# Causal masks of the max pass, contracted over keys

### Which function is being tuned?

```python
Q1, Q2 = (Q[..., :dh], Q[..., dh:])
K1, K2 = (K[..., :dh], K[..., dh:])
causal = jnp.tril(jnp.ones((N, N), jnp.bool_))
A1 = jnp.einsum('bhqd,bhkd->bhqk', Q1, K1) * scaling
A2 = jnp.einsum('bhqd,bhkd->bhqk', Q2, K2) * scaling
A1 = jnp.where(causal, A1, neg_inf)
A2 = jnp.where(causal, A2, neg_inf)
attn = jax.nn.softmax(A1, -1) - lam * jax.nn.softmax(A2, -1)
O = jnp.einsum('bhqk,bhkd->bhqd', attn, V)
```

### What does the change do?

The mask of a block was the sum of two products that contract over queries: identity rows as weights, causal rows as the moving side; the first product covered all 128 key columns, the second the last 64. Now each product contracts over 64 keys: the weights are rows of the transposed causal tile, the moving side is one 64x64 identity, and each product fills its own 64 key columns. Two loads fewer fill the constant tiles.

```diff
--- before.py
+++ after.py
@@ -81,7 +81,7 @@
         ident_bf = sb("ident_bf", [P, P], BF16)
         causal_bf = sb("causal_bf", [P, P], BF16)
         diag_l = sb("diag_l", [P, 2, P], BF16)
-        diag_r = sb("diag_r", [P, 2, P], BF16)
+        diag_r = sb("diag_r", [P, 64], BF16)
         shift_col = sb("shift_col", [P, 1])
         w_rows = sb("w_rows", [P, 8, P])
         w_qkv = sb("w_qkv", [P, 6, P])
@@ -210,10 +210,10 @@
 
                 sp.wait_ge(s_const, 7)
                 for half in range(2):
+                    at = slice(64 * half, 64 * half + 64)
+                    sp.dma_start(diag_r[at, :], ident_bf[0:64, 0:64]).then_inc(s_diag, 16)
                     for part in range(2):
-                        for dst, src in ((diag_l, ident_bf), (diag_r, causal_bf)):
-                            sp.dma_start(dst[64 * half:64 * half + 64, part, :], src[64 * part:64 * part + 64, :])\
-                              .then_inc(s_diag, 16)
+                        sp.dma_start(diag_l[at, part, :], causal_bf[64 * part:64 * part + 64, :]).then_inc(s_diag, 16)
 
             @block.gpsimd
             def _(pool):
@@ -222,10 +222,10 @@
                 nc.gpsimd.memset(causal_bf[:, :], 0.0).then_inc(s_const, 1)
                 nc.gpsimd.memset(shift_col[:, :], 0.5 * LOG_SHIFT * LN2).then_inc(s_const, 1)
                 pool.wait_ge(s_const, 4)
-                for tile, op, fill in ((ident, ALU.not_equal, 1.0), (ident_bf, ALU.not_equal, 1.0),
-                                       (causal_bf, ALU.is_ge, NEG)):
+                for tile, op, fill, sign in ((ident, ALU.not_equal, 1.0, 1), (ident_bf, ALU.not_equal, 1.0, 1),
+                                             (causal_bf, ALU.is_ge, NEG, -1)):
                     nc.gpsimd.affine_select(out=tile[:, :], in_=tile[:, :], compare_op=op, fill=fill, base=0,
-                                            pattern=[[-1, P]], channel_multiplier=1).then_inc(s_const, 1)
+                                            pattern=[[-sign, P]], channel_multiplier=sign).then_inc(s_const, 1)
 
 
                 nc.gpsimd.memset(k_st[:, :, :], 1.0).then_inc(s_kones, 1)
@@ -745,10 +745,10 @@
                         r0, s = rows(p, c)
                         nc.tensor.matmul(bank[:, a * w:(a + 1) * w], q_st[r0:r0 + KR, s, qb * P:w],
                                          k_st[r0:r0 + KR, s, 0:w], start=True, stop=False)
-                        nc.tensor.matmul(bank[:, (a + 1) * w - P:(a + 1) * w], diag_l[r0:r0 + 64, 0, :],
-                                         diag_r[r0:r0 + 64, 0, :], start=False, stop=False)
-                        ins = nc.tensor.matmul(bank[:, (a + 1) * w - 64:(a + 1) * w], diag_l[r0:r0 + 64, 1, :],
-                                               diag_r[r0:r0 + 64, 1, 64:P], start=False, stop=True)
+                        for part in range(2):
+                            k0 = (a + 1) * w - P + 64 * part
+                            ins = nc.tensor.matmul(bank[:, k0:k0 + 64], diag_l[r0:r0 + 64, part, :],
+                                                   diag_r[r0:r0 + 64, :], start=False, stop=(part == 1))
                     ins.then_inc(s_max, 1)
 
                 def max_transpose(at):
@@ -833,7 +833,7 @@
                                 max_transpose(rows_ahead)
 
                 pe.wait_ge(s_zero, 1)
-                pe.wait_ge(s_diag, 16 * 8)
+                pe.wait_ge(s_diag, 16 * 6)
                 for n in range(MAX_AHEAD):
                     for k in range(MT):
                         max_tile((0, n, n), k)
```

### What does the profiler show before the change?

How to read it: one execution, slowest core, us unless ns; L and a number is a source line. 1 busy time by engine, 2 the same in 40 slices (tenths; PEclk the granted TensorE clock), 3 DMA queues, 4 the chain that set the end, 5 groups by cost and what they waited for, 6 DMA issues and landing times. The chain is left out here.

```text
span 885.7 us, 24434 instructions
## 1 busy us (share of the span) xinstructions
PE 692.2 (78%) x7456; PEld 398.3 (45%) x7456; DVE 694.7 (78%) x1787; ACT 553.4 (62%) x1009; POOL 400.9 (45%) x975
## 2 busy tenths in 40 slices
PE   1867299999979989997998997999978655498910
PEld 1434164555544544553554554555532652365610
DVE  6674488889878977886886896889871589688997
ACT  1654127777757776775775775777776455367614
POOL 4454225555545554553554554556556422001143
PEclk9999558999989998998998998999998888699965
DMA  4899931221221121211221122121100000000003
GB/s 125 281 407 406 367 95 42 66 66 50 64 68 44 48 64 45 66 54 38 65 67 46 52 59 68 44 57 55 28 4 2 1 1 0 1 1 0 2 0 95
DMA packets 67658, 67.38 MB, mean 76 GB/s; under 512 B 10017, under 2 KB 58210, under 8 KB 67554
## 3 DMA queue, kind: packets, MB, share of 16 engines
q1 hardware_dynamic: 67554, 65.90, 23.2%
HBM read 33.23 MB, written 31.72 MB: 73 GB/s over the span
## 5 line engine op out<-in xcount | busy, mean ns | idle before, releaser
L907 DVE TENSOR_REDUCE nmax<-psum 128x1 f32<-128x512 f32 (+3 forms) x768 | 410.9, 594 | 76.0 <-PE psum L750 75.2
L878 ACT ACTIVATE probs<-psum 128x512 f32<-128x512 f32 x640 | 353.3, 593 | 152.6 <-PE psum L778 150.9
L683 POOL TENSOR_SCALAR_AFFINE_SELECT probs<-probs 128x256 f32<-128x256 f32 (+1 forms) x448 | 188.9, 442 | 224.8 <-ACT probs L878 224.8
L746 PE MATMUL psum<-k_st,q_st 48*128 48x512 bf16 (+3 forms) x1024 | 261.0, 317 | 20.4 <-DVE psum L957 17.0
L778 PE MATMUL psum<-q_st,k_st 51*128 51x128 bf16 (+3 forms) x1024 | 226.3, 310 | 22.6 <-issue 18.0
L748 PE MATMUL psum<-diag_r,diag_l 64*128 64x128 bf16 x1024 | 210.3, 226 | 0.0
L750 PE MATMUL psum<-diag_r,diag_l 64*128 64x64 bf16 x1024 | 188.0, 194 | 0.0
L796 PE MATMUL psum<-probs,v_aug 128*17 128x512 f32 (+3 forms) x2048 | 184.1, 455 | 0.3 <-POOL probs L683 0.3
L778 PEld LDWEIGHTS psum<-q_st,k_st 51*128 51x128 bf16 x1024 | 68.4, 95 | 144.4 <-ACT probs L878 103.2
L750 PEld LDWEIGHTS psum<-diag_r,diag_l 64*128 64x128 bf16 x1024 | 102.2, 100 | 37.6 <-issue 7.5
L748 PEld LDWEIGHTS psum<-diag_r,diag_l 64*128 64x128 bf16 x1024 | 96.9, 98 | 7.8 <-issue 1.4
(11 more groups left out here) (159 smaller groups left out, 870.6 us busy)
## 6 DMA issues: line engine op xcount, KB each, us to landing
q_st<-q_scratch SPq DMA_DIRECT2D x128, 96.0 KB, 2.3
k_st<-k_scratch SPq DMA_DIRECT2D x128, 96.0 KB, 2.4
q_scratch<-probs SPq DMA_DIRECT2D x16, 384.0 KB, 4.0
k_scratch<-probs SPq DMA_DIRECT2D x16, 384.0 KB, 4.1
v_scratch<-v_out SPq DMA_DIRECT2D x8, 544.0 KB, 5.7
v_aug<-v_scratch SPq DMA_DIRECT2D x64, 68.0 KB, 1.8
q_scratch<-probs SPq DMA_DIRECT2D x16, 256.0 KB, 4.1
k_scratch<-probs SPq DMA_DIRECT2D x16, 256.0 KB, 4.0
```

What stands on the lines that cost most here:

```text
L683: ins = nc.gpsimd.affine_select(out=v, in_=v, compare_op=ALU.is_ge, fill=0.0, base=0, pattern=[[0, v.shape[1]], [1, P]], channel_multiplie ...
L746: nc.tensor.matmul(bank[:, a * w:(a + 1) * w], q_st[r0:r0 + KR, s, qb * P:w], k_st[r0:r0 + KR, s, 0:w], start=True, stop=False)
L878: nc.scalar.activation(probs[:, p % 2, g, j % 2], psum[:, exp_bank(p, j), :], ACT.Exp, scale=SCALE).then_inc(s_prob, 1)
L907: nc.vector.tensor_reduce(nmax[:, p % 2, qb, combos[0]:combos[-1] + 1:2], bank[:, 0:len(combos) * w].rearrange("p (a n) -> p a n", n=w), A ...
```

### How fast was the old version?

| | before |
|---|---|
| median of 3 runs | 889.54 us (887.32 to 890.15) |
| profiled execution | 887.43 us |
| its span in the profile | 885.7 us |
| TensorE matmul busy | 692.2 us (78%) |
| TensorE weight load busy (overlaps) | 398.3 us (45%) |
| VectorE busy | 694.7 us (78%) |
| ScalarE busy | 553.4 us (62%) |
| GpSimd busy | 400.9 us (45%) |
| L748, 1024 matmuls of 128 columns | 210.3 us, mean 226 ns |
| L750, 1024 matmuls of 64 columns | 188.0 us, mean 194 ns |
| granted clock, 40 to 130 us | 0.76 |
| granted clock, 413 to 460 us | 1.00 |

### What did the forecast say?

TensorE was taken to set the pace nearly everywhere in the attention loop; 12.5 us over its 62 pairs and about 1 us after restarts gave 889.5 - 13.5 = 876 us, range 867 to 885 us.

### Did it help?

About level: a run takes 0.48% more time than it did.

The kernel after takes 892.05 us, the median of 10 runs (890.11 to 893.04), and the kernel before in the same comparison 887.37 us, also of 10. The ratio is 1.0048 with an interval of 1.0033 to 1.0063: the change makes the kernel slower by 0.5%, about 4.7 us. The span of the profiled execution grew from 885.7 to 889.9 us, by 4.2 us.

What follows compares the result with a forecast made beforehand.

Steps and rivals of the forecast that it cites:

- the sum: Forecast total for the whole kernel: 889.5 us before the change less 13.5 us gained gives 876 us.
- A mask costs less by 0.027 us: Attention loop, TensorE: each mask should fall from about 0.085 to about 0.06 us, 0.43 us a pair if all counted.
- The strongest way to a slower kernel: 64-row weight load doesn't fit behind a 64-column matmul; each mask takes 0.03 us more: 14 us, 904 us; chance of slower 0.05.
- 0.2 us a pair of heads, 12.5 us in the loop: Attention loop: 7.5 masks on the path times 0.027 us give 0.2 us a pair, 12.5 us over 62 pairs.
- 7 or 8 of a pair's 16 masks: Masks on the path, taking TensorE's longer row half in each stretch between two groups of value matmuls.
- VectorE, which takes the row maxima of the masked tiles, can follow: Attention loop: VectorE can keep up with faster masks, since it waits about 0.8 us a pair for these tiles.
- win about 1 us more: Pairs at a lower clock after each loop restart: about 1 us gained beyond the 12.5 us of the loop.
- wins nothing, as I had said: Masks of the last piece and next pair's first two lie in TensorE's 0.5 us wait for ScalarE's row-maxima copy: no gain.

### Why was the prediction wrong?

I forecast 876 us, faster by 13.5 us; the kernel became slower by 4.7 us. Of the 18.2 us between the two, 9.0 are a loss outside the attention loop, for which the sum had no term, and 8.7 a gain in the loop that was put too high (13.5 us, measured 4.8).

**The term that was missing: addresses. It is the main cause.** The sum counted TensorE columns in the loop and nothing else. The diff also shrank a constant tile from 512 to 128 bytes per partition, and that moved the tiles behind it in SBUF by 384 bytes, the large ones that are stored and loaded by DMA from multiples of 256 bytes to 128 bytes off one. The projection stage ahead of the attention loop, in which the DMA engines are busy throughout, then moved 383 in place of 404 GB/s, and the first pair of heads was finished 6.1 us later. With the new masks kept and 384 unused bytes put behind the small tile, the kernel took 883.57 us in place of 892.05 us; with the old masks kept and 128 unused bytes put in, it took 895.81 us in place of 888.58 us, with the whole loss outside the loop. The first is a loss undone by addresses alone, the second the same loss made by addresses alone. With 128 unused bytes under the new masks, which gives another multiple of 256, the kernel took 883.45 us. With only the tile of the split queries and keys (and the temporaries behind it) moved by 128 bytes, the kernel took 888.98 us, and the first pair was finished 5.7 us later than with all tiles at multiples of 256 bytes, so most of the delay lies with that tile, whose stores are the bulk of the stage. Behind the loop the kernel after lost another 2.9 us, of which 0.6 us are output stores from moved tiles and about 2 us stay unexplained.

The Trainium skill, page "DMA: Bandwidth & Descriptors", section "How a descriptor splits into AXI transactions", says that a transaction must start at an address that is a multiple of 256 bytes, so that a descriptor that starts elsewhere fetches bytes it doesn't use. An estimate from that page: the stores of queries and keys move 3072, 2048 and 1024 bytes at a time, as often each, and those of values 4352 bytes; from 128 bytes off each needs 4 beats of 32 bytes more, 100 for 96, 68 for 64, 36 for 32 and 140 for 136, together about 6% more for the stage. This agrees with the case: from 404 to 383 GB/s a byte takes 5.5% longer. But no view here shows single transactions, so the mechanism behind the loss is not shown by these runs, only that the address makes it; the remainders 0 and 128 modulo 256 bytes are the only ones that were tried.

**A mask costs less by 0.027 us: right.** The mask of one block, now two matmuls of 64 columns, holds back its follower by 0.06 us; before it was 0.06 us for the first part and 0.02 to 0.03 us for the second. The strongest way to a slower kernel that I named, weight loads that don't fit behind 64 columns, did not happen.

**0.2 us a pair of heads, 12.5 us in the loop: the mechanism was right, the size was off.** I let 7 or 8 of a pair's 16 masks count. The steady pair went from 8.13 to 7.99 us, by 0.14 us, what 5 masks are worth, and the loop won 4.8 us. (Masks run in 61 pairs of the loop, not 62: the max pass is three pairs ahead, MAX_AHEAD in the kernel, and not two. That changes the sum by 0.2 us.) Two steps failed.

One is that VectorE, which takes the row maxima of the masked tiles, can follow since it waits about 0.8 us a pair for them. In a steady pair of the kernel before it is a single wait of 0.61 us, behind the second group of value matmuls; the 0.8 us took in two longer ones, of 1.59 and 0.85 us, behind a loop restart. And it doesn't lie where it matters. The rows of one steady pair of the kernel before, in order of time (the transposes of the outputs, which open the pair, the three groups of value matmuls, the transposes of the maxima, and, of the kernel before, the next pair):

```profile
441.20 0.63 PE L812 MATMUL psum<-ident,o_t 128*128 128x128 f32 x4 [0.52 <-ACT nrow L861]
...
442.64 1.05 PE L796 MATMUL psum<-probs,v_aug 128*17 128x512 f32 x8
442.71 2.67 DVE L907 TENSOR_REDUCE nmax<-psum 128x1 f32<-128x512 f32 x5
...
444.40 1.06 PE L796 MATMUL psum<-probs,v_aug 128*17 128x384 f32 x16
...
446.00 1.16 DVE L907 TENSOR_REDUCE nmax<-psum 128x2 f32<-128x512 f32 x2 [0.61 <-PE psum L750]
446.11 0.63 PE L796 MATMUL psum<-probs,v_aug 128*17 128x256 f32 x8
...
447.38 0.39 PE L764 MATMUL psum<-ident_bf,nparts 128*12 128x128 bf16 x4
...
449.33 0.63 PE L812 MATMUL psum<-ident,o_t 128*128 128x128 f32 x4 [0.52 <-ACT nrow L861]
```

and of the kernel after:

```profile
444.39 0.63 PE L812 MATMUL psum<-ident,o_t 128*128 128x128 f32 x4 [0.50 <-ACT nrow L861]
...
445.77 1.05 PE L796 MATMUL psum<-probs,v_aug 128*17 128x512 f32 x8
445.89 2.67 DVE L907 TENSOR_REDUCE nmax<-psum 128x1 f32<-128x512 f32 x5
...
447.55 1.06 PE L796 MATMUL psum<-probs,v_aug 128*17 128x384 f32 x16
...
449.21 0.63 PE L796 MATMUL psum<-probs,v_aug 128*17 128x256 f32 x8
...
450.43 0.39 PE L764 MATMUL psum<-ident_bf,nparts 128*12 128x128 bf16 x4
```

Counted from the opening transposes, the three value groups stand at 1.44, 3.20 and 4.91 us before and at 1.38, 3.16 and 4.82 us after, the transposes of the maxima at 6.18 and 6.04. So the first stretch wins 0.06 us, the second gives 0.02 back, the third and fourth win 0.05 each, and the rest of the pair, in which TensorE waits for ScalarE, wins nothing, as I had said. As I read it, the second gives nothing because its second max tile waits for a place in the ring of three PSUM banks, which VectorE frees. The weight load of that tile's key matmul, before:

```profile
444.04 0.09 PEld L746 LDWEIGHTS psum<-k_st,q_st 48*128 48x128 bf16 x1
```

and after:

```profile
447.22 0.09 PEld L746 LDWEIGHTS psum<-k_st,q_st 48*128 48x128 bf16 x1
```

In both it starts 1.33 us after VectorE began its run of reductions (442.71 and 445.89). That run starts 1.51 and 1.50 us behind the opening transposes, since VectorE first works off their result: a chain in which no mask stands. This is read from two traces and was not tested by a run.

The other is that I let the pairs behind a restart of the hardware loop over rows, which run at a lower clock, win about 1 us more. They lost: the two intervals from pair to pair around each of the five restarts took 23.0 us on average before and 23.5 us after (115.1 and 117.3 us in all), though the two pairs hold the same work as ever. TensorE's first matmul after a restart, before:

```profile
404.23 0.38 PE L778 MATMUL psum<-q_st,k_st 51*128 51x512 bf16 x1 [3.76 <-issue]
```

and after:

```profile
407.81 0.60 PE L778 MATMUL psum<-q_st,k_st 51*128 51x512 bf16 x1 [4.28 <-issue]
```

TensorE stands idle for 3.4 to 3.8 us at the five restarts before, and for 4.1 to 4.6 us in the kernel after and in the three kernels that have its masks and some padding. With the old masks and the tiles moved by 128 bytes it is 3.4 to 4.0 us, so the longer gap goes with the new masks and not with the addresses. What in them makes it longer is open; it was not tried. Over the loop the other intervals won 7.0 us together and the restarts took back 2.2. In the four kernels with the new masks the loop took 538.5 to 541.3 us, in place of 543.5 us, and the restarts make the difference among them.

**The range.** Even with the addresses mended the time, 883.5 us, lies near the upper end of my 867 to 885 us. The new masks by themselves are worth about 5 us (0.4%, 888.58 to 883.57 us), and the addresses that come with them cost about 8 us elsewhere.

### What carries over to other kernels?

When a diff changes the size of a tile in SBUF, work out where the tiles behind it land: in a stage that the DMAs set, 128 bytes off a multiple of 256 cost 5% of the rate here, 6 to 7 us of a stage that the diff doesn't touch. Pad the small tile until the large ones behind it begin at multiples of 256 bytes again, as 128 and 384 unused bytes did here; declaring small tiles last may do as well, but was not tried. And when a trace shows a loss, first cut the span at rows that both traces have: here one table separated a gain of 4.8 us in the loop from a loss of 9 us around it.

An engine's waits summed over a period don't tell whether it can follow a faster neighbour. What counts is the slack at each point where the two meet; here, as two traces read, a chain through the ring of PSUM banks left none in one stretch of four.

### What did the runs show of the hardware?

In the projection stage the rate of the stores from SBUF depended on their start address modulo 256 bytes: from 30 to 95 us it was 404, 403 and 403 GB/s with the tiles at 0 modulo 256 (at two different places), 383 and 381 GB/s with all tiles at 128, 387 GB/s with the split queries and keys alone at 128. The remainder modulo 512 made no difference (883.57 and 883.45 us).

TensorE's clock fell at the loop restarts, before the first matmul or just behind it, and the length of the idle time alone doesn't decide which. Windows of the kernel before, around the restart at 404.23 us (PE, PEld, DVE, ACT and POOL busy, granted clock, DMA share, GB/s):

```profile
404.00:405.00 1.00, 0.77 (x9) 0.53 (x9) 0.12 (x1) 0.27 (x1) 0.00 (x0) 0.96 0.10 23
405.00:406.00 1.00, 1.00 (x5) 0.71 (x4) 1.00 (x2) 0.82 (x2) 0.01 (x1) 0.50 0.28 65
...
412.00:413.00 1.00, 1.00 (x19) 0.37 (x13) 0.61 (x2) 0.62 (x2) 0.22 (x1) 1.00 0.00 0
```

and of the kernel after, around that at 407.81 us:

```profile
408.00:409.00 1.00, 1.00 (x8) 0.63 (x7) 0.31 (x1) 0.47 (x1) 0.00 (x0) 0.50 0.39 79
...
416.00:417.00 1.00, 1.00 (x26) 0.55 (x18) 0.38 (x1) 0.42 (x2) 0.45 (x2) 1.00 0.00 0
```

After an idle time of 3.76 us the first matmuls still ran at a granted clock of 0.96 of 2.4 GHz, and the clock was at 0.50, 1.2 GHz, in the next microsecond; after 4.28 us it was at 0.50 from the first on. In both it came back to full some 8 us after the restart. But another restart of the kernel before began at the lower clock after a shorter idle time (0.60 us for the first matmul, in place of 0.38 us at 404.23):

```profile
260.15 0.60 PE L778 MATMUL psum<-q_st,k_st 51*128 51x512 bf16 x1 [3.54 <-issue]
```

And with the old masks and the tiles moved by 128 bytes the first matmul took 0.60 us after 3.52 and 3.76 us of idle time, but 0.38 us after 3.98 us.
